# VectorE makes the low part of the attention output before the row maximum in every slot

**Profiler page.** The page is one execution under the profiler, slowest core; times in us unless marked ns, Lnnn a source line. Parts: engine busy times, 40 slices in busy tenths (PEclk is TensorE's granted clock), DMA queues, the critical chain, the costliest instruction groups (busy, mean ns, idle before and its releaser), DMA issues.

```text
span 2385.1 us, 59477 instructions
## 1 busy us (share of the span) xinstructions
PE 2294.8 (96%) x15361; PEld 2067.9 (87%) x15361; DVE 1743.4 (73%) x5982; ACT 1287.4 (54%) x2984; POOL 1102.3 (46%) x1335
## 2 busy tenths in 40 slices
PE   4799999999999999999999999999999999999996
PEld 3789999998989999999898999999898999999981
DVE  7677777777777777777777777777777777777767
ACT  4455555555555555555555555555555555555545
POOL 2445445445445444544544544544645544544450
PEclk7899999999999999999999999999999999999999
DMA  8777777778877777777877777777878767777753
GB/s 271 222 205 227 215 221 215 210 214 239 237 236 219 214 214 215 221 220 227 239 234 215 220 209 215 222 221 214 237 241 231 213 203 209 204 204 203 205 161 128
DMA packets 723842, 516.80 MB, mean 217 GB/s; under 512 B 82400, under 2 KB 648816, under 8 KB 723696
## 3 DMA queue, kind: packets, MB, share of 16 engines
q1 hardware_dynamic: 538176, 310.38, 44.9%
q0 software_dynamic: 37408, 134.78, 18.7%
q10 hardware_dynamic: 148112, 70.06, 10.5%
HBM read 475.59 MB, written 39.32 MB: 216 GB/s over the span
## 4 chain that ended last, share of the span: by engine, by line
PE 85%; DVE 5%; SPq 4%; issue 2%; ACT 2%; ACTq 1%; DMA 1%; POOL 0%; DVEq 0%; POOLq 0%
PE pF L1256 33%; PE pO L1348 18%; PE pS L1256 15%; PE pPT L1329 9%; PE pO L1349 4%; PE pQ L1301 3%; SPq L357 2%; PE pPN L1330 2%; DVE PB L978 1%; ACT PB L759 1%; ACTq L357 1%; DVE QU L1023 1%; SPq L353 0%; DVE QU L1012 0%; SPq L369 0%
## 5 line engine op out<-in xcount | busy, mean ns | idle before, releaser
L759 ACT ACTIVATE PB<-PB,BIAS 128x544 f32<-128x544 f32 x512 | 384.1, 750 | 646.1 <-DVE BIAS L978 645.6
L978 DVE CUSTOM_DVE_ANT_0 PB<-pS,MASK 128x544 f32<-128x544 f32 x512 | 369.8, 722 | 304.3 <-PE pS L1256 300.1
L1348 PEld LDWEIGHTS pO<-PTS,VV 128*128 128x128 f32 x4096 | 526.3, 192 | 75.1 <-DVE OTL L966 44.1
L1348 PE MATMUL pO<-PTS,VV 128*128 128x128 f32 x4096 | 547.1, 277 | 31.0 <-DVE OTL L966 30.3
L618 POOL DMA_INDIRECT VV<-in_vc,IDXC x256 | 263.6, 1030 | 568.1 <-PE pO L1349 356.4
L1256 PE MATMUL pS<-KK,QTH 128*128 128x288 f32 (+1 forms) x2048 | 458.3, 313 | 3.3 <-DMA KK<-kd 1.6
L639 POOL TENSOR_TENSOR RSTD<-RV,EXPO 128x4 f32<-128x4 f32 (+1 forms) x192 | 181.2, 944 | 449.4 <-DVE RV L1016 449.4
L1256 PE MATMUL pF<-WH,XH 128*128 128x512 f32 x768 | 315.5, 411 | 22.0 <-DVE WL L966 12.6
L1329 PE MATMUL pPT<-IDENT,PB 128*128 128x128 f32 x2048 | 333.7, 286 | 2.3 <-DVE PB L993 2.3
L651 POOL TENSOR_TENSOR QU<-QU,TAB 128x512 f32<-128x512 f32 (+1 forms) x192 | 266.2, 1387 | 136.1 <-DVE QU L1023 136.0
L1256 PEld LDWEIGHTS pS<-KK,QTH 128*128 128x128 f32 x2048 | 323.5, 192 | 4.3 <-issue 4.0
(11 more groups left out here) (110 smaller groups left out, 4003.8 us busy)
## 6 DMA issues: line engine op xcount, KB each, us to landing
KK<-kd SPq DMA_DIRECT2D x3080, 64.0 KB
KK<-kd ACTq DMA_DIRECT2D x1016, 64.0 KB
accd<-ACC SPq DMA_DIRECT2D x64, 256.0 KB, 3.4
XR<-in_xT SPq DMA_DIRECT2D x63, 256.0 KB, 3.3
kd<-KOUT SPq DMA_DIRECT2D x25, 512.0 KB, 3.3
ACC<-accd SPq DMA_DIRECT2D x48, 256.0 KB
STAGE<-in_wqkv SPq DMA_DIRECT2D x13, 512.0 KB
KIN<-in_kT SPq DMA_DIRECT2D x25, 256.0 KB, 4.4
```

Source lines behind the costliest of these rows:

```text
L759: nc.scalar.activation(PB[:, u % 2, :], PB[:, u % 2, :], ACT.Exp, bias=BIAS[:, u:u + 1], scale=-1.0, accum_out=RSUM[:, u:u + 1]).then_inc( ...
L978: nc.vector.tensor_tensor_reduce(out=PB[:, u % 2, :], in0=pSC, in1=MASK[:, u // 2 % 2, :], scale=SCALE, scalar=3e38, op0=ALU.add, op1=ALU.min,
L1348: mm(pO[:, 0:P], VV[:, b, k, hk * D:(hk + 1) * D], PTS[:, u % 2, k, :], start=(k == 0), stop=False)
```

**Old kernel.**

| | before |
|---|---|
| time, median of 3 | 2389.66 us (2388.34 to 2392.62) |
| profiled execution | 2386.95 us, span 2385.1 us |
| TensorE busy | 2294.8 us, 96% |
| VectorE busy | 1743.4 us, 73% |
| ScalarE busy | 1287.4 us, 54% |
| TensorE, share of the chain that ended last | 85% |
| VectorE, share of that chain | 5% |

**Reference program.**

```python
q, k, v = x @ Wq.T, x @ Wk.T, x @ Wv.T            # heads of 128
q, k = rope(rmsnorm(q, q_norm_w), pos), rope(rmsnorm(k, k_norm_w), pos)
k_all = concat([k_cache[block_table], k]); v_all = concat([v_cache[block_table], v])
scores = where(valid, q @ k_all.T / sqrt(128), -1e30)
x = x + (softmax(scores) @ v_all) @ Wo.T
h = gelu(einsum('bct,bch->bht', x * cmask, W_sess[s]) + b_sess[s])
x = x + (einsum('bht,hs->bst', h, W2) + b2) * tmask
```

**Patch.** In each of the eight slots VectorE issues `otl` of slot u-3 ahead of `masked` of slot u, where it was issued behind it. No instruction is added, removed or resized, and the other engines' programs stay the same.

```diff
             def tile(p, T, t, par, ahead, nxt, c):
                 first = known(T) == 0
                 for u in range(UN):
-                    masked(T, u)
                     if not (first and u < 3):
                         otl(T, u - 3, par)
+                    masked(T, u)
                     if not (first and u < 1):
                         pn(T, u - 1)
                     norm(T, u)
```

**Effect.** The kernel now needs 1.4% more time.

The kernel became slower: 2424.43 us (2422.81 to 2425.64) against 2390.76 us for the kernel before in the same runs, a ratio of 1.0145 with a 95% interval of 1.0133 to 1.0157. That is 34 us, outside the range that was given.

The account below looks back on a forecast made before the run. TensorE, busy 96% of the span, was taken to bound the kernel. Stalls of 8 and 2 us, with 3 us back, made 7 us more: 2396 us, 8 times in 10 between 2385 and 2408 us.

Parts of the forecast that it names:

- the wait that the prediction named: Turn of slot 7's probabilities: TensorE stalls about 0.35 us in some 24 tiles, 8 us; in the other 40, 2 us.
- The low output ahead of the maximum costs time, since it had been made while ScalarE took the exponential.: Later slots on VectorE: maximum, exponential and normalisation delayed by about 0.25 us, idle before the reciprocal growing as much.
- The delay adds up in slots 4 to 7, and TensorE waits for the normalisation of slot 7: 10 us.: VectorE's backlog in slots 4 to 7 delays slot 7's normalisation 0.7 to 1.0 us; TensorE stalls 8 and 2 us.
- the 0.61 us between the two that the prediction counted as spare: Slot 7's probabilities ready to their turn on TensorE, in the tile with the cache split on VectorE: 0.61 us.
- In the first four slots VectorE idles before the maximum, and the low output fits into that gap.: First four slots: VectorE idles before the row maximum until the scores are there; the 0.28 us low output fits.
- TensorE meets the delay at one place, the turn of the probabilities.: The only TensorE stalls summed were at the turn of slot 7's probabilities: 8 us and 2 us.
- The waits for the low output give back 3 us.: TensorE's 18 waits for the low output, at the start and pass changes, 30.3 us in all: 3 us back.

**Why the prediction had the direction right and the size wrong.**

The main cause is that the low part of the queries' last third came too late for the scores of slot 1. VectorE makes it in slot 0, behind the row maximum and the normalisation. The order of the change moved that row maximum from 1.31 to 2.29 us after the start of its scores (medians over 63 tiles, all but the first). In the kernel before, the scores of slot 1 started 0.51 us behind the end of that low part (median); in the changed kernel they start 0.15 us behind it in all 63 tiles. So TensorE had about 0.36 us to spare there, and now it waits in every one of these tiles. It lost 24.1 us at that place in all. With that low part made ahead of the normalisation (its high part, on ScalarE, ahead of the exponential) and the rest of the change kept, the time fell from 2424.43 to 2403.43 us; the same move in the kernel before changed nothing (2390.02 us).

The direction was not luck: the wait that the prediction named, at the turn of slot 7's probabilities, is there, and without the one that it missed the loss was 14 us (2403.43 us), against the 7 us that it forecast.

- *The low output ahead of the maximum costs time, since it had been made while ScalarE took the exponential.* Right. VectorE's idle time before the reciprocal grew from 215.0 to 318.4 us, about 0.20 us in each of 512 slots, the same in slot 0 as in slot 7; the prediction had 0.25 us.
- *The delay adds up in slots 4 to 7, and TensorE waits for the normalisation of slot 7: 10 us.* Right in kind and nearly in size: the normalisation came 0.75 us later (median), inside the 0.7 to 1.0 us of the prediction, and the turn of those probabilities came 12.0 us later in all. Not all of the 0.61 us between the two that the prediction counted as spare was spare: in 23 tiles of the changed kernel the turn starts 0.24 us behind the end of the normalisation, in ten 0.06 us. Inside the first three passes, tiles behind one with the split of the cached keys on VectorE lost a mean of 0.46 us each, where the prediction had 0.35 us, the others about 0.1 us. With the new order in slot 7 alone the turn lost 1.8 us, with the new order in slots 1 to 7 12.1 us, so the delay does add up.
- *In the first four slots VectorE idles before the maximum, and the low output fits into that gap.* This step failed, for slot 0. In the kernel before, VectorE idled ahead of that maximum for more than 0.15 us in only 34 of 63 tiles, with a median of 0.25 us in these, and the low output takes 0.28 us. In the other tiles the gap is shorter or missing: VectorE comes late from slot 7, and behind it from the low part of the next x. In slot 0 the low output also waits for ScalarE's copy, which ScalarE takes only after it has issued transfers of keys. In one tile of the changed kernel that cost 0.25 us of idle time, and 0.35 us passed from the start of the low output to that of the maximum; over the whole span these waits in slot 0 are 22.3 us in 52 tiles. Slots 1 to 3 are as the prediction had them inside a pass: the new order there alone cost 3 us, which lie in the last tiles of the first three passes.
- *TensorE meets the delay at one place, the turn of the probabilities.* This step failed, and it is the larger miss. The term for the scores of slot 1, which wait for the low part of the queries, was missing from the sum; it measured 24.1 us. The backlog from slots 4 to 7 alone put the row maximum of slot 0 at 1.70 us (the old order in slot 0 alone, 2402.56 us), and slot 0's own low output put it at 1.80 us (the new order in slot 0 alone, 2398.71 us). Each is 0.4 to 0.5 us later than before, about what the scores of slot 1 could spare: the first cost them 0.1 us in all (the late turn put them off as well, and they still started 0.48 us behind the low part, median), the second 11.0 us. Together they make 1.0 us, and the scores of slot 1 lost 24.1 us. That is why 13 and 9 us apart became 34 us together.
- *The waits for the low output give back 3 us.* Near. Slot 7 became 8.3 us shorter, but slots 1 to 6 grew by 6.5 us together, most of it near the changes of pass, and about 2 us stayed.

Slot 0 became 37.8 us longer, so the sum over the slots is 37.8 - 8.3 + 6.5 = 36.0 us, against 35.9 us between the two spans.

The Trainium skill, "PSUM — Partial Sum Buffer", section "Engine vs sequencer instructions", says that the queues of ScalarE, VectorE and GpSimd are strictly first in, first out. The trace agrees: in slot 0 of one tile of the changed kernel the last matmul of the scores ended at 889.19 and VectorE was free at 890.19, but the maximum stood behind the low output, which waited for ScalarE, and started at 890.79.

How the delay of slot 0 divides between the wait for ScalarE's copy and the low output's own time was not tried apart.

**What to carry to other kernels.**

An operation that runs in the shadow of another engine's work costs little there; moved ahead of the work that feeds that engine, it puts that work off (here by about 0.20 us in a slot, for an operation of 0.28 us), and whatever it waits for is put in front of that work too. The distance between the end of an operation and the start of the one that needs it is not all slack: here scores that waited started 0.15 us behind what they waited for, and turns in most of their waits 0.24 us. Before such a move, list every later operation of the same engine that another engine waits for, also those made once a tile, and write down how early each is; a sum that follows one consumer, as the one here did, is not enough. Delays that each fit into the slack of a path can still fail together, since the slack is spent once.

**What the runs showed of the hardware and the profile.**

In this case TensorE's waits understate the loss when only the matmul rows are read. The row for QTL has 10.0 us, but the scores lost 24.1 us; a large part stands with the weight loads and names no releaser. The two kernels' weight loads before the scores, after and then before:

```profile
PEld pS L1256 <- issue: 21.5, 47, 1.8
```

```profile
PEld pS L1256 <- issue: 4.0, 3, 1.9
```

In the kernel with the changed order and the earlier low part of the queries that row is 2.5 us. TensorE's busy time grew by 16.4 us (2294.8 to 2311.2) with the same instructions, so a part of the lost time seems to be counted as busy; the distances between starts, and not the busy share, showed where the time went.
